# Cross-attention scores from fp32 keys held on chip, in place of keys split into three bf16 parts

### What is the reference?

```python
q = _split_heads(Q @ W_q.T + b_q)        # 16 batches, 16 heads, 56 x 8
k = _split_heads(K @ W_k.T + b_k)        # 16 batches, 16 heads, 1500 x 8
v = _split_heads(V @ W_v.T + b_v)
scores = jnp.einsum('bhqd,bhkd->bhqk', q, k) / jnp.sqrt(jnp.float32(D_K))
probs = jax.nn.softmax(scores, axis=-1)
ctx = jnp.einsum('bhqk,bhkd->bhqd', probs, v)
return ctx @ W_o.T + b_o
```

### Which lines change?

K is kept in fp32 on chip (KT_), with nothing split and nothing written to DRAM. Rows 0 to 63 hold the even heads of the eight pairs, rows 64 to 127 the odd ones, partition 8w+g being column w of pair g. The queries are one product per tile, spread into block-diagonal columns (QB) by a VectorE instruction with a mask. The first scores are fp32 products over 64 rows; the scores of 125 keys are two fp32 products over 64 rows and 448 columns, to each of which a bf16 product with a matrix of ones adds the shift. The bias of V is added at the end; V's copies go from VectorE to ACT; PE's loop over pairs of batches is unrolled; the first scores run half a dozen items further ahead; the late weights are loaded earlier. Cut to its core:

```diff
-        def split_k(engine, ops, b, n):
-            ops.tensor_tensor(kr, kf[:, n, :], kp[:, n, 0, :], ALU.subtract).then_inc(cross_r1, 1)
-            ops.tensor_tensor(kp[:, n, 1, :], kf[:, n, :], kp[:, n, 0, :], ALU.subtract).then_inc(cross_k2, 1)
...
-            ops.tensor_tensor(kp[:, n, 2, :], kr, kp[:, n, 1, :], ALU.subtract).then_inc(cross_k3, 1)
+        def first_items(kt):
+            at = 2 * (kt + AHEAD)      # AHEAD = 3
+            return [(1 + (at + k) // (THIRDS * XG), (at + k) % (THIRDS * XG)) for k in (0, 1)]
...
-            def stack_third(b, u, n, first=False):
-                sp.dma_start(k_scratch[u, :, :, lo:lo + KC].rearrange("c p n -> p c n"), kp[:, n])\
...
-                    sp.dma_start(KS[u][at:at + rows_, :, lo:lo + KC],
...
-                    for n in range(XG):
-                        ins = mm(bank(u, 2, 2)[0:STACK, n * TILE:(n + 1) * TILE], WQS[:, n, :], XNT[:, u, :])
-                    ins.then_inc(attn_stack, 1)
+                    mm(bank(u, 2)[:, 0:TILE], WQP, XNT[:, u, :]).then_inc(attn_stack, 1)
...
             def first_scores(b, u, q):
-                mm(ps[0:XQ, 5 + q % 2, 0:KC], QS[0:STACK, b, h, :], KS[u][0:STACK, h, n * KC:(n + 1) * KC])\
+                n, g = q // XG, q % XG
+                lo, at = 64 * (g % 2), g // 2 * XQ
...
+                mm(ps[0:XQ, 5 + q % 2, 0:KC], QB[lo:lo + 64, b, at:at + XQ], KT_[u][lo:lo + 64, n * KC:(n + 1) * KC])\
                     .then_inc(cross_smax, 1)
...
-            def scores(b, u, kt):
-                for h in range(XG):
-                    ins = mm(ps[0:KN, 2 * (kt % 2) + h // 4, (h % 4) * XQ:(h % 4 + 1) * XQ],
-                             KS[u][0:SHIFT + 1, h, kt * KN:(kt + 1) * KN], QS[0:SHIFT + 1, b, h, :])
+            def products(b, u, kt, t):
+                lo = 64 * t
+                mm(ps[0:KN, 2 * (kt % 2) + t, 0:XH], KT_[u][lo:lo + 64, kt * KN:(kt + 1) * KN], QB[lo:lo + 64, b, :], stop=False)
+
+            def shifted(u, kt, t):
+                lo = 64 * t
+                return mm(ps[0:KN, 2 * (kt % 2) + t, 0:XH], onesb[lo:lo + 64, :], SH[lo:lo + 64, u, :], start=False)
...
+                    if items:
+                        first_scores(*items[0])
+                    if following:
+                        if following[2] == 0:
+                            pe.wait_ge(cross_shifted, b + 2)
+                        products(*following, 1)
+                        shifted(following[1], following[2], 1)
+                        products(*following, 0)
+                    if items:
+                        first_scores(*items[1])
+                    if following:
+                        shifted(following[1], following[2], 0).then_inc(cross_scores, 1)
+                    outputs(b, u, kt)
...
-            with pe.Fori(0, PAIRS - 1) as p:
+            for p in range(PAIRS - 1):
                 cross(p, 0)
                 cross(p, 1)
...
-                nc.scalar.activation(kp[:, n, 0, :], ps[:, 7, 0:KC], ACT.Identity, bias=bias)
-                nc.scalar.activation(kf[:, n, :], ps[:, 7, 0:KC], ACT.Identity, bias=bias).then_inc(cross_kf, 1)
+                nc.scalar.activation(KT_[u][:, n * KC:(n + 1) * KC], ps[:, 7, 0:KC], ACT.Identity, bias=PC[:, P_BK:P_BK + 1])\
+                    .then_inc(cross_k, 1)
...
+                    for b in (0, 1):
+                        ins = nc.vector.scalar_tensor_tensor(
+                            QB[:, 4 * i + 2 * u + b, :].rearrange("p (h q) -> p h q", q=S),
+                            over(bank(u, 2)[:, HALF * b:HALF * b + S], XG), BQ[:, 0:1],
+                            wide(BLK[:, :], S), ALU.add, ALU.mult)
```

More of the change, by code:

```diff
@@ L90, in decoder_kernel @@
         XNT = sb("XNT", [128, 2, TILE])
-        QS = sb("QS", [SHIFT + 1, B, XG, XQ], bf16)
+        QB = sb("QB", [128, B, XH])
+        SH = sb("SH", [128, 2, XH], bf16)
         PO = sb("PO", [128, PAIRS, 2, 2, TILE])
@@ L96, in decoder_kernel @@
         FW2 = sb("FW2", [128, E * F0 // 128, D])
-        ones = sb("ones", [125, XG * SK // 125], bf16)
+        onesb = sb("onesb", [128, KN], bf16)
+        BLK = sb("BLK", [128, XG])
+        BQ, BV = sb("BQ", [128, 1]), sb("BV", [128, 1])
         mask8 = sb("mask8", [128, PAIRS], mybir.dt.uint8)
@@ L120, in decoder_kernel @@
         WQ, WK, WV, WO = take(INNER), take(INNER), take(2, 8 * DH), take(8, D)
-        WQS = take(XG, STACK)
+        WQS, WQP = take(XG, 2 * XD), take(D)
         work = place[0]
@@ L125, in decoder_kernel @@
         XFT = take(2, TILE)
-        q_work = place[0]
         XF = take(2, D)
[L128 to L135, removed]
+        CX = [take(SK) for _ in range(2)]
+        KT_ = [take(SK) for _ in range(2)]
         PX = [take(XG, XQ) for _ in range(2)]
         MX, CM, CB = take(XG, THIRDS), take(XG), take(XG, dt=bf16)
[L138 to L142, removed]
         VX = [take(KT, VROW) for _ in range(2)]
@@ L177, in decoder_kernel @@
         ps = ctx.enter_context(nc.psum_tensor("ps", [128, 8, 512], f32))
[L178 to L182, removed]
+        (load_passed, load_consts, load_tokens, load_attn_w, load_rest_w, load_middle_w, load_late_w, load_context) = signals(
+            "load", "passed consts tokens attn_w rest_w middle_w late_w context")
         (ln_stats, ln_moments, ln_variance, ln_rstd) = signals(
@@ L186, in decoder_kernel @@
          attn_v, attn_scores, attn_top, attn_shifted, attn_expd, attn_steps, attn_probs, attn_probsT, attn_pT,
-         attn_pv, attn_o, attn_proj, attn_sum, attn_x1, attn_normed2, attn_xT2, attn_xnT2, attn_stack, attn_qf,
-         attn_q1, attn_r1, attn_q2, attn_r2, attn_qstack) = signals(
+         attn_pv, attn_o, attn_proj, attn_sum, attn_x1, attn_normed2, attn_xT2, attn_xnT2, attn_stack, attn_qf) = signals(
             "attn", "cleared normed xT xnT q_proj k_proj v_proj q k v scores top shifted expd steps probs probsT pT pv o "
-            "proj sum x1 normed2 xT2 xnT2 stack qf q1 r1 q2 r2 qstack")
-        (cross_cleared, cross_ctx0, cross_ctx1, cross_k_proj, cross_kf, cross_r1, cross_k2, cross_k3, cross_out0,
-         cross_out1, cross_out2, cross_in0, cross_in1, cross_in2, cross_v_proj, cross_v, cross_smax, cross_top,
+            "proj sum x1 normed2 xT2 xnT2 stack qf")
+        (cross_cleared, cross_ctx0, cross_ctx1, cross_k_proj, cross_k, cross_v_proj, cross_v, cross_smax, cross_top,
          cross_best, cross_negated, cross_shift, cross_shifted, cross_scores, cross_probs, cross_pv, cross_o) = signals(
-            "cross", "cleared ctx0 ctx1 k_proj kf r1 k2 k3 out0 out1 out2 in0 in1 in2 v_proj v smax top best negated shift "
-            "shifted scores probs pv o")
+            "cross", "cleared ctx0 ctx1 k_proj k v_proj v smax top best negated shift shifted scores probs pv o")
         (tail_copied, tail_turned, tail_steps, tail_ctx, tail_ctxT, tail_ctxS, tail_proj, tail_sum, tail_x2,
@@ L304, in decoder_kernel @@
         XS = [XN[:, u, :] for u in (0, 1)]
+        REST = 11 + 2 * XD + 1
         @block.sync
@@ L316, in _ @@
                              (WO, a_wo.rearrange("(j p) d -> p j d", p=128)),
-                             (WQS.rearrange("p a b -> p (a b)"), x_wq), (XWK[:, :], x_wk), (XWV[:, :], x_wv),
+                             (WQS, x_wq.rearrange("d (g s) -> d g s", s=STACK)[:, :, 0:2 * XD]), (XWK[:, :], x_wk),
+                             *((XWV[:, t * D // 2:(t + 1) * D // 2].rearrange("d (j w) -> d j w", w=XD),
+                                x_wv.rearrange("d (j t w) -> t d j w", t=2, w=XD)[t]) for t in (0, 1)),
+                             *((BQ[XG * w:XG * (w + 1), 0:1], cols[w:w + 1, P_BQ:P_BQ + XG].rearrange("o g -> g o"))
+                               for w in range(2 * XD)),
+                             (BV[:, 0:1], rows[0:1, R_BV:R_BV + D].rearrange("o d -> d o")),
                              (XWO[:, :], x_wo), (FW1[:, :, :], f_w1.rearrange("e p h -> p e h")),
@@ L341, in load_ctx @@
                 sp.dma_start(CX[u], ctx_t[b, :, :]).then_inc((cross_ctx0, cross_ctx1)[u], 16)
-            def stack_third(b, u, n, first=False):
-                lo = n * KC
-                sp.wait_ge(cross_k3, THIRDS * b + n + 1)
-                apart(sp)
-                sp.dma_start(k_scratch[u, :, :, lo:lo + KC].rearrange("c p n -> p c n"), kp[:, n])\
[L348 to L356, removed]
-                    sp.dma_start(KS[u][at:at + rows_, :, lo:lo + KC],
[L358 to L374, removed]
-            load_ctx(2, 0)
[L377 to L384, removed]
+            load_ctx(2, 0)
+            load_ctx(3, 1)
             for dst, src in ((RWK, r_wk), (RWKR, r_wkr), (RWV, r_wv), (RWO, r_wo.rearrange("(j p) d -> p j d", p=128)),
@@ L388, in _ @@
                 sp.dma_start(dst, src).then_inc(load_late_w, 16)
+            with sp.Fori(2, PAIRS) as p:
+                load_ctx(2 * p, 0)
+                load_ctx(2 * p + 1, 1)
             sp.wait_ge(tail_acc, 2 * E * N2 + 1)
@@ L584, in cross @@
                 b = 2 * turn + u
```

(194 more changed lines are left out.)

76 lines of the change are left out of this document (20 added, 56 removed).

### Where does the old version spend its time?

One profiled execution on the slowest core, in us unless ns is written; L12 is line 12 of the kernel. 1 busy time (PEld: TensorE's weight loads), 2 busy tenths in 40 slices (PEclk: granted clock), 3 DMA queues, 4 the chain that ended last, 5 costly groups with the idle time before them and its releaser, 6 DMA issues.

```text
span 1115.8 us, 26952 instructions
## 1 busy us (share of the span) xinstructions
PE 930.6 (83%) x10592; PEld 717.2 (64%) x10592; DVE 606.4 (54%) x1410; ACT 464.2 (42%) x678; POOL 285.9 (26%) x232
## 2 busy tenths in 40 slices
PE   6988657689999999999998988867677977985898
PEld 5777543366666666666666777745566866975588
DVE  3444545456666666666666355555555445324625
ACT  3466542255555555555555545423212021221132
POOL 3123302223333333333332010023204334330000
PEclk9999885699999999999999899977668989976899
DMA  8000027557777777777776060000000000000000
GB/s 281 2 0 0 1 77 147 114 126 153 152 151 151 151 153 159 155 155 156 155 155 125 2 226 0 1 20 0 0 1 1 1 0 0 0 2 19 1 1 17
DMA packets 71587, 84.02 MB, mean 75 GB/s; under 512 B 4588, under 2 KB 65012, under 8 KB 71540
## 3 DMA queue, kind: packets, MB, share of 16 engines
q1 hardware_dynamic: 71542, 83.39, 32.9%
HBM read 64.46 MB, written 18.91 MB: 75 GB/s over the span
## 4 chain that ended last, share of the span: by engine, by line
PE 31%; issue 23%; DMA 17%; POOL 10%; DVE 7%; ACT 7%; SPq 3%; POOLq 0%; ACTq 0%; DVEq 0%
PE ps L223 30%; DMA k_parts<-arena 9%; DMA arena<-k_parts 7%; SPq L357 2%; POOL arena L1229 2%; ACT arena L898 2%; PE ps L411 2%; POOL rstd L277 1%; POOL arena L296 1%; POOL arena L292 1%; POOL arena L293 1%; ACT QS L916 1%; POOL sm L1208 1%; POOL arena L1235 1%; DVE arena L1314 1%
## 5 line engine op out<-in xcount | busy, mean ns | idle before, releaser
L223 PE MATMUL ps<-arena 125*32 125x112 f32 (+8 forms) x6832 | 416.9, 270 | 34.8 <-ACT arena L898 12.2
L223 PEld LDWEIGHTS ps<-arena 125*32 125x32 f32 (+4 forms) x6832 | 325.7, 140 | 133.8 <-issue 100.7
L1321 DVE TENSOR_REDUCE arena<-ps 112x1 f32<-112x500 f32 x384 | 252.7, 677 | 144.8 <-PE ps L223 143.9
L1004 ACT ACTIVATE arena<-ps 125x896 f32<-125x896 f32 x192 | 176.2, 918 | 163.8 <-PE ps L223 162.8
L898 ACT ACTIVATE arena<-ps 128x1024 f32<-128x1024 f32 (+7 forms) x121 | 88.5, 745 | 262.3 <-PE ps L223 135.8
L223 PE MATMUL ps<-arena,QS 96*112 96x500 bf16 x384 | 159.3, 425 | 17.9 <-DMA arena<-k_parts 11.4
L223 PEld LDWEIGHTS ps<-QS,arena 97*125 97x125 bf16 x1536 | 122.5, 141 | 19.8 <-issue 6.9
L223 PE MATMUL ps<-QS,arena 97*125 (+1 forms) x1536 | 127.3, 226 | 1.1 <-ACT QS L898 1.1
L292 POOL TENSOR_TENSOR arena<-arena 128x500 f32<-128x500 f32 x45 | 51.1, 1136 | 296.7 <-ACT arena L991 296.7
L411 PE MATMUL ps<-CT,arena 128*128 128x128 f32 x352 | 60.2, 320 | 51.0 <-DVE arena L1496 11.8
L223 PEld LDWEIGHTS ps<-arena,QS 96*112 (+1 forms) x384 | 50.8, 134 | 71.5 <-issue 36.9
(11 more groups left out here) (145 smaller groups left out, 841.3 us busy)
## 6 DMA issues: line engine op xcount, KB each, us to landing
k_parts<-arena SPq DMA_DIRECT2D x48, 375.0 KB, 3.4
arena<-k_parts SPq DMA_DIRECT2D x48, 375.0 KB, 5.1
arena<-in_ctx_t SPq DMA_DIRECT2D x16, 750.0 KB, 6.9
arena<-k_parts SPq DMA_DIRECT2D x48, 250.0 KB, 5.7
arena<-k_parts SPq DMA_DIRECT2D x48, 125.0 KB, 5.8
arena<-in_l_w SPq DMA_DIRECT2D x1, 2048.0 KB, 12.7
FW<-in_f_w SPq DMA_DIRECT2D x1, 1024.0 KB, 7.5
arena<-in_a_wq SPq DMA_DIRECT2D x1, 512.0 KB, 4.3
```

What stands on the lines that cost most here:

```text
L223: return nc.tensor.matmul(o, lhsT, rhs, start=start, stop=stop, **kw)
L1004: nc.scalar.activation(PX[kt % 2][0:KN].rearrange("p (a h) q -> p a (h q)", a=2), ps[0:KN, 2 * (kt % 2):2 * (kt % 2) + 2, 0:4 * XQ], ACT.E ...
L1321: nc.vector.tensor_reduce(MX[0:XQ, q % XG, q // XG:q // XG + 1], ps[0:XQ, 5 + q % 2, 0:KC], AX.X, ALU.max)\
```

### How long did it take before?

| what | value |
|---|---|
| time, median of 3 runs | 1113.84 us (1107.61 to 1115.4) |
| the profiled execution: its own span | 1115.8 us |
| PE busy, PE weight loads | 930.6 us (83%), 717.2 us (64%) |
| DVE, ACT, POOL busy | 606.4, 464.2, 285.9 us |
| DMA | 84.02 MB, 75 GB/s over the span |
| chain that ended last | PE 31%, issue 23%, DMA 17%, POOL 10%, DVE 7%, ACT 7% |
| 30 to 80 us (self-attention) | PE busy 43.06 of 50, granted clock 1.00 |
| 130 to 180 us (its end, run-up of the cross-attention) | PE busy 31.29 of 50, clock 0.70 |
| 180 to 200 us (run-up) | PE busy 15.40 of 20, clock 0.50 |
| 200 to 220 us | PE busy 12.10 of 20, clock 0.67 |
| 280 to 560 us (cross-attention, steady) | PE busy 260.68 of 280, DVE 192.82, ACT 160.66, POOL 104.35, clock 1.00, DMA share 0.73 |

### What was expected?

The prediction took TensorE to bound the cross-attention, where fp32 products replace bf16 ones. From 1114 us it added 135 for the cross-attention and took off 50 for run-up and self-attention: 1199 us, range 1135 to 1300.

### What happened to the run time?

Run time went up by 12.2%.

The changed kernel takes 1248.16 us (median of 4 runs, 1247.05 to 1249.41); the kernel before took 1111.53 us (median of 4 runs) beside it. The ratio is 1.1224, with a 95% interval of 1.1173 to 1.1276: slower by 12%. The profiled execution of the changed kernel spans 1245.8 us, against 1115.8 before.

A forecast was written before the change was run, and what follows sets the result against it.

The forecast's parts named there:

- the sign: Whole kernel: slower by over 1%, given a chance of 0.80; within 1% 0.08, faster by over 1% 0.12.
- TensorE bounds the steady stretch, and the maxima don't: Cross-attention: TensorE busy 260.68 of 280 us at full clock; VectorE's maxima are 16 us of a 27.1 us batch.
- A product of 500 columns costs 0.83 us, and row halves overlap 1.8-fold, so a batch takes 35.8 us: Cross-attention batch: products 42.5 us one after another, 23.6 with halves overlapping; with outputs, projections and shift 35.8 us.
- The factor of 1.8: Cross-attention row halves: assumed overlap, set below the 2.6 at a time read from self-attention's products on changing quarters.
- The best case set against it: Cross-attention halves overlap fully, 31.5 us a batch; run-up and self-attention give back 75 us; kernel ends at about 1110 us.
- The shift products cost 0.19 us each, shared by two halves: Cross-attention: 24 bf16 shift products a batch at some 0.19 us each, estimated as a quarter of 0.75.
- The K traffic bound little in the steady stretch: Steady cross-attention: K's traffic goes, but it bound little there; no separate size given.
- The cross-attention becomes 135 us longer: Cross-attention: +130 us over 15 batches, and +5 for the last batch, without work ahead.
- The run-up becomes about 20 us shorter: Run-up, with K parts through DRAM and a context-load wait ending at 216 us: shorter by about 20 us.
- Much of the run-up runs at a clock of 0.5 to 0.7: Run-up before the change: much of it at this clock, counted within the part becoming about 20 us shorter.
- Self-attention gives back 25 to 30 us: Four self-attention iterations: each loses 3.3 of 3.75 us of stacked query products and about 4 us of ACT copies.
- the two gains: Run-up about 20 us shorter and self-attention 25 to 30 us shorter, entered in the sum as 50 us.

### Why was the prediction right about the sign and short by 49 us?

Forecast were 1199 us, in a range of 1135 to 1300; measured were 1248.16, slower by 12%.

The main cause of the slowdown is TensorE's time for the cross-attention's 64-row fp32 products. A batch went from 27.60 to 36.61 us, and 13 such batches make 117 of the 130 us between the two profiled executions. With keys and queries in bf16 and the same program order a batch took 22.3 us and the whole kernel 1010 us: fp32 in place of bf16 costs 14.3 us of a batch. The rest of the change gives 5.3 of it back (22.3 against 27.60), which no run divides further. Per group of 125 keys TensorE now makes two fp32 products of 500 columns and two of 448, where it made two and eight short bf16 ones; although the two halves of the rows work at once, the fp32 products take longer than those did.

Step by step:

- *TensorE bounds the steady stretch, and the maxima don't.* Right: in the changed kernel's steady stretch TensorE shows no idle time, while VectorE idles 152.7 us of 280 waiting for it.
- *A product of 500 columns costs 0.83 us, and row halves overlap 1.8-fold, so a batch takes 35.8 us.* Right: the first scores, products and shifts of a group took 1.98 us, where one after another they would take 3.54 by these prices, 1.79-fold, and a batch took 36.61 us. With the products put in order by half the kernel took 1338 us, so the overlap is worth real time. The factor of 1.8 was the author's guess from quarters of the array, and it came out. The best case set against it, 31.5 us a batch with the halves overlapping fully, does not add up: two at once would be 42.5 / 2 + 12.3 = 33.5 us. The Trainium skill, page "TensorEngine Tiling (Array Packing)", section "Theoretical Speedup", gives up to 2x for a dimension of at most 64; the trace agrees, at 1.79.
- *The shift products cost 0.19 us each, shared by two halves.* Right: without them a batch took 2.27 us less, 0.19 per group, and the kernel 1212 us.
- *The K traffic bound little in the steady stretch.* Right by the trace of before, though no run isolates it: from 280 to 560 us TensorE waited 7.4 us for K's parts and 7.0 us for loads of the context, together 1.4 us of a batch.
- *The cross-attention becomes 135 us longer.* Measured: 125 us (117.2 + 8.6 - 0.7), the smaller part of the error, in the other direction. Batch 0 became no longer: against its longer products went a wait of 6.64 us for the context load and a clock of 0.78 over the batch, now 0.97. The forecast had counted this wait, which ends at 216 us, to the run-up, but it lies within batch 0.
- *The run-up becomes about 20 us shorter.* This is the step that failed. It became 20.1 us longer, 65.6 us against 45.5. The split and the trip through DRAM went as thought: from the first projection of K to the first of the first scores it took 2.8 us, where it had taken 16.7. But the forecast put the first scores that must be made in the run-up at nothing, and they became fp32 in a stretch at a granted clock of 0.50, TensorE's 1.2 GHz: a pair of them took 2.78 us, where it had taken 1.43 at the same clock, which is some 16 us over the 12 pairs of batch 0 (an estimate). Six first scores of batch 1, which are now made ahead, took another 7.4 us, from 198.93 to 206.29. The projections of V and of the next K stood between the first scores before and now stand behind them, each waiting some 0.7 us for ACT; what this order costs no run isolates.
- *Much of the run-up runs at a clock of 0.5 to 0.7.* Seen, but counted only as part of what would become shorter. The removal of waits didn't bring the full clock: it stayed at 0.50 from 150 to 180 us with TensorE busy 26.0 of 30 us. With full-array bf16 products added ahead and between, the clock rose to 1.00, a pair of first scores took 1.86 us, the run-up 49.6 us, and the kernel 1232 us. So the clock is worth 16 us even after paying for the added products, and even so the run-up was 4 us longer than before the change.
- *Self-attention gives back 25 to 30 us.* Half: 15.45 us. Seven of eight stacked products and ACT's copies did go, but the one product left per tile must be spread by VectorE, in four instructions of 2.46 us in all for two tiles, and the scores of self-attention wait 2.21 us for them. They then run in a stretch at a granted clock of 0.58 (82 to 86 us) and take 3.18 us, where they had taken 2 x 1.15. An iteration became 3.05 us shorter, not 7. The step took a removed cost for a removed stretch of the chain, and didn't ask what the new VectorE work would hold up.

Together the two gains were forecast at 50 us and came to a loss of 4.6 us, which is a miss of 55 us; the cross-attention's 10 us less than forecast makes up for a part. The other 4 us lie between the spans of the profiled executions and the times that the forecast starts from and is held against.

The Trainium skill, page "TensorE: Matmul & The Clock Gate", section "What's actually happening", says that the throttled clock is the default and that activity releases it. The added products are a case of it: the clock rose from 0.50 to 1.00 while TensorE ran 20 full-array products back to back. The run-up without them is not: TensorE was busy 26.0 of 30 us, and the clock stayed at 0.50.

### What carries over to other kernels?

Price a change of number format by the time of its columns first: here an fp32 product of 500 columns took 0.85 us, fp32 in place of bf16 cost 14.3 us of a batch of 36.6, and two row halves at once, 1.79-fold, did not pay for it. A stage that fills a pipeline once deserves a sum of its own, with the new products in it and the clock granted there: here 24 first scores in fp32 at half clock took more than the removed waits gave back, and the removal of waits from a stretch at half clock does not bring the full clock by itself. When a producer becomes cheaper on one engine, look for the instruction that takes over on another, and for who waits for it.

### What did the runs show of the hardware that was not expected?

- TensorE kept a granted clock of 0.50 from 150 to 200 us while busy 26.0 of 30 and 15.55 of 20 us, with pairs of 64-row fp32 products and waits of up to 0.8 us between them. With 20 full-array bf16 products in a row ahead of them it was 0.50 from 141 to 145 us and 0.98 from 145 to 150, while these ran, and it then stayed at 1.00 from 175 to 180 us with TensorE busy 3.18 of 5 us.
- Products of the two row halves don't start in program order. With the halves in turn, a first score of rows 64 to 127 started about 405.28 us, while the product of rows 0 to 63 ahead of it in the program started at 405.69. The Trainium skill, page "TensorE: Matmul & The Clock Gate", section "The mechanism", has matmuls strictly in program order in start and end; this trace shows otherwise. So the order by half cost 6.0 us a batch, and not the 16 expected of halves one after another.
